# Identity and prefix made on GpSimd, another load order, scores of a tile in two banks, one bias row, and another order of the engines' work

### Which function is being tuned?

```python
def reference(x, ctx, ...):                                   # x, ctx: (32, 64, 128) f32
    x = x + retention(layernorm(x), ctx, ctx)                 # 16 heads of 8, rotary, decay, causal
    x = x + bitlinear(gelu(bitlinear(layernorm(x), w1)), w2)  # 128 -> 512 -> 128
    x = x + attention(layernorm(x), ctx, ctx)                 # Wq, Wk, Wv, Wo with biases
    x = x + ffn(layernorm(x))
    return x

def bitlinear(x, w):        # both sides quantised
    s = clip(mean(abs(w)), 1e-5);  wq = clip(round(w / s), -1, 1) * s
    q = 127 / clip(max(abs(x), -1), 1e-5);  xq = clip(round(x * q), -128, 127) / q
    return xq @ wq.T

def ffn(x):                 # butterfly: 9 stages of 2x2 mixes over 512 features
    h = butterfly(x @ W_exp + b_exp, up_weights)
    h = butterfly(gelu(h + up_bias), down_weights)
    return h @ W_con + b_con + down_bias
```

### What was edited?

`ident` and `prefix` come from GpSimd instead of from memory. w1 and w2 are loaded ahead of the attention's context, and both are summed early. `ke` is made straight from PSUM with a bias per head group, three pieces on ScalarE and one on VectorE. The banks are dealt out anew; the scores of one tile fill two banks. bo and bv @ wo are added up once in a row. The last transposed weights are evacuated in halves by two engines. The lists of all engines are in a new order.

```diff
-    "x_pack": _columns(("x_tok", TILES * D), ("prefix", P)),
+    "x_pack": _columns(("x_tok", TILES * D)),
-    "ctx_pack": _columns(("ident", P), ("c_feat", TILES * P), ("wk", D), ("bk", 1), ("mask4", H4)),
+    "ctx_pack": _columns(("c_feat", TILES * P), ("wk", D), ("bk4", H4), ("mask4", H4)),
...
-            for name in ("k_pack", "x_pack", "q_pack", "ctx_pack", "w1_pack", "w2_pack", "dn_pack", "attn_pack"):
+            for name in ("k_pack", "x_pack", "q_pack", "w1_pack", "w2_pack", "ctx_pack", "attn_pack", "dn_pack"):
...
 # GpSimd
+            gp.wait_ge(ones_ok, 1)
+            nc.gpsimd.affine_select(prefix[:], ones[:], pattern=[[1, P]], compare_op=ALU.is_ge, fill=0.0, base=0,
+                                    channel_multiplier=-1).then_inc(tri_ok, 1)
+            nc.gpsimd.affine_select(ident[:], ones[:], pattern=[[1, P]], compare_op=ALU.is_equal, fill=0.0, base=0,
+                                    channel_multiplier=-1).then_inc(ident_ok, 1)
+            gp.wait_ge(tri_ok, 1)
+            nc.gpsimd.memset(prefix[0:S, S:2 * S], 0.0).then_inc(prefix_ok, 1)
...
             reciprocal_std(0, 1)
-            scale_far()
             compare_w2(0)
             reciprocal_std(1, 0)
             compare_w2(1)
             reciprocal_std(1, 1)
             join_w2()
-            add_far()
-            for s in range(1, 6):
+            for s in range(1, 7):
                 tree_up(s)
             reciprocal_std(2, 0)
-            tree_up(6)
+            scale_far()
             reciprocal_std(2, 1)
+            add_far()
             for s in range(1, 7):
                 tree_down(s)
             scale_up(0)
...
 # ScalarE
-            evacuate_k()
             rstd_diagonal(0)
-            spread_k(0)
             weight_sums(0)
+            weight_sums(1)
             rstd_diagonal(1)
-            spread_k(1)
             round_w1()
-            weight_sums(1)
-            spread_k(2)
             cast_w1()
-            spread_k(3)
             round_x(0)
             copy_x1(0)
             gelu(0)
+            spread_k(0)
             round_x(1)
+            spread_k(1)
             gelu(1)
...
-            evacuate_pt(1, 1)
+            evacuate_last_pt()
+            evacuate_dnrows()
 
             load_table(ACT.Gelu)
+            evacuate_wup()
             copy_x3(0)
-            evacuate_wup()
...
 # VectorE
             scale_w1()
-            apply_state(1, 1)
-            clip_w1()
+            weight_mean(1)
+            thresholds_w2()
             raw_statistics(1, 0)
             statistics(1, 0)
             centre_x(0)
             guard_variance(1, 0)
+            apply_state(1, 1)
+            clip_w1()
             measure_x(0)
             step_x(0)
             quantise_x(0)
-            weight_mean(1)
-            thresholds_w2()
             raw_statistics(1, 1)
             statistics(1, 1)
-            dequantise_x(0)
             centre_x(1)
             guard_variance(1, 1)
+            dequantise_x(0)
...
             divide_values(0)
+            evacuate_last_pt()
             invert_weights(1)
+            divide_values(1)
             raw_statistics(3, 0)
             statistics(3, 0)
             guard_variance(3, 0)
-            divide_values(1)
             normalise3(0)
-            evacuate_wdn()
             raw_statistics(3, 1)
             statistics(3, 1)
             guard_variance(3, 1)
             evacuate_xm(0)
             normalise3(1)
+            evacuate_wdn()
...
 # TensorE
             def residual_o(t):
 
                 pe.wait_ge(x2_copied, t + 1)
-                pe.wait_ge(a_sh, 3 + t)
-                nc.tensor.matmul(x3[t][:, 0:D], ident, x2[:, t], start=True, stop=False)
+                if t:
+                    pe.wait_ge(f_dnrows, 1)
+                nc.tensor.matmul(x3[t][:, 0:D], ident[:], x2[:, t], start=True, stop=False)
+                pe.wait_ge(a_row, 1)
+                nc.tensor.matmul(x3[t][:, 0:D], ones[0:1, :], bias_row[:], start=False, stop=False)
+
+            def sum_bias():
+
+                pe.wait_ge(loaded["attn_pack"], 16)
                 pe.wait_ge(d_rows, 32)
-                nc.tensor.matmul(x3[t][:, 0:D], ones[0:1, :], bo_row[:], start=False, stop=False)
-                nc.tensor.matmul(x3[t][:, 0:D], field["bv"].broadcast_to([P, P]), field["wo"], start=False, stop=False)
+                pe.wait_ge(w_mean, 1)
+                nc.tensor.matmul(bias_sum, field["bv"], field["wo"], start=True, stop=False)
+                nc.tensor.matmul(bias_sum, ones[0:1, 0:1], bo_row[:], start=False, stop=True).then_inc(a_bias, 1)
...
             states(1, 0)
-            project_k()
             residual_x(0)
             sum_dims(0, 0)
             weight_total(0)
+            weight_total(1)
+            sum_dims(0, 1)
             states(1, 1)
-            sum_dims(0, 1)
             residual_x(1)
             sum_dims(1, 0)
-            weight_total(1)
             sum_dims(1, 1)
-            keep_warm(0, 1)
+            project_k()
             transpose_xq(0)
             keep_warm(0, 2)
             hidden(0)
-            keep_warm(1, 1)
+            keep_warm(1, 2)
             transpose_xq(1)
             keep_warm(1, 2)
             hidden(1)
+            sum_bias()
             project_v()
-            pe.wait_ge(w_mean, 2)
-            keep_warm(6, 2)
             transpose_gq(0, 0)
             transpose_gq(0, 1)
             keep_warm(0, 2)
             ternary_out(0)
-            mix_down_near(0)
             keep_warm(0, 1)
             transpose_gq(1, 0)
             transpose_gq(1, 1)
-            mix_down_near(1)
+            up_low(0)
             ternary_out(1)
-            mix_down_near(2)
             transpose_xn(0)
-            mix_down_near(3)
+            up_low(1)
             project_q(0)
-            keep_warm(1, 2)
-            scores(0, 0)
-            scores(0, 1)
+            keep_warm(4, 1)
+            scores(0)
             transpose_xn(1)
-            up_low(0)
+            keep_warm(6, 1)
             project_q(1)
-            up_low(1)
-            scores(1, 0)
-            scores(1, 1)
+            residual_o(0)
+            scores(1)
             transpose_p(0, 0)
-            keep_warm(2, 2)
+            mix_down_near(0)
             transpose_p(0, 1)
             values(0, 0)
             transpose_p(1, 0)
-            residual_o(0)
+            mix_down_near(1)
             values(0, 1)
             transpose_p(1, 1)
+            mix_down_near(2)
+            mix_down_near(3)
             values(1, 0)
             project_o(0)
+            values(1, 1)
             residual_o(1)
-            values(1, 1)
+            transpose_up()
+            transpose_xm(0)
+            project_o(1)
+            up_mlp(0)
             down_low()
-            transpose_up()
-            project_o(1)
-            transpose_xm(0)
-            keep_warm(2, 1)
-            up_mlp(0)
+            transpose_xm(1)
             residual_m(0)
-            transpose_xm(1)
-            down_mlp(0, (0, 1))
             up_mlp(1)
-            down_mlp(0, (2, 3))
+            down_mlp(0, range(NC))
             residual_m(1)
             down_mlp(1, range(NC))
```

More of the change, by code:

```diff
@@ L76, in program @@
         ones = sb("ones", [P, P])
+        ident = sb("ident", [P, P])
+        prefix = sb("prefix", [P, P])
+        bias_row = sb("bias_row", [1, D])
         k_u = sb("k_u", [P, TILES, 2, D])
@@ L143, in program @@
         warm = sb("warm", [P, 1], BF16)
-        zero_vz, zero_oz, oz_ok, ones_ok, half_ok, warm_ok, scratch_ok = (
-            sem(n) for n in ("zero_vz", "zero_oz", "oz_ok", "ones_ok", "half_ok", "warm_ok", "scratch_ok"))
+        zero_vz, zero_oz, oz_ok, ones_ok, half_ok, warm_ok, scratch_ok, ident_ok, tri_ok, prefix_ok = (
+            sem(n) for n in ("zero_vz", "zero_oz", "oz_ok", "ones_ok", "half_ok", "warm_ok", "scratch_ok", "ident_ok",
+                             "tri_ok", "prefix_ok"))
         r_ku, r_k, r_kv, r_s, r_pr = ([sem(f"r_{n}{t}") for t in range(TILES)] for n in ("ku", "k", "kv", "s", "pr"))
@@ L162, in program @@
         t_gq, t_gt = ([sem(f"t_{n}{t}") for t in range(TILES)] for n in ("gq", "gt"))
-        a_kp, a_ks, a_ke, a_vp, a_vz, a_xn, a_tr, a_xt, a_q, a_qt = (
-            sem(f"a_{n}") for n in ("kp", "ks", "ke", "vp", "vz", "xn", "tr", "xt", "q", "qt"))
+        a_kp, a_ke, a_vp, a_vz, a_xn, a_tr, a_xt, a_q, a_qt, a_bias, a_row, a_half = (
+            sem(f"a_{n}") for n in ("kp", "ke", "vp", "vz", "xn", "tr", "xt", "q", "qt", "bias", "row", "half"))
         a_s, a_mx, a_sh, a_p, a_ptr, a_den, a_pv, a_rd, a_ot = (
@@ L186, in program @@
         wcon = field["wcon"].rearrange("p (c o) -> p c o", c=NC)
-        k0 = bank[6][:, 0:D]
+        k0 = bank[7][:, 0:D]
         state = [[bank[2 * t + j] for j in range(2)] for t in range(TILES)]
         retained = [bank[4 + t] for t in range(TILES)]
-        totals = bank[6]
-        k_proj = bank[7]
```

(166 more changed lines are left out.)

15 lines of the change are left out of this document (7 added, 8 removed).

### What does the profiler show before the change?

One profiled execution on the slowest core, in us unless ns is written; L12 is line 12 of the kernel. 1 busy time (PEld: TensorE's weight loads), 2 busy tenths in 40 slices (PEclk: granted clock), 3 DMA queues, 4 the chain that ended last, 5 costly groups with the idle time before them and its releaser, 6 DMA issues.

```text
span 56.4 us, 1038 instructions; the slowest of 8 cores (54.2 to 56.4 us)
## 1 busy us (share of the span) xinstructions
PE 45.5 (81%) x352; PEld 31.2 (55%) x356; DVE 30.7 (54%) x85; ACT 25.9 (46%) x66; POOL 30.7 (54%) x49
## 2 busy tenths in 40 slices
PE   3998797799990099999699889299999992799930
PEld 1331444769920036639593645287987971779820
DVE  0019999339941999706873999804530659520220
ACT  4507904989430414069436791980076005174300
POOL 6509988960069999740848869999910030300000
PEclk9999999999999755558999999999999999999999
DMA  0799989999600000000000000000000000000011
GB/s 0 191 236 162 246 262 324 307 304 327 234 17 0 0 0 12 0 6 0 0 0 0 0 6 0 0 12 0 0 0 0 0 0 6 0 0 12 0 46 46
DMA packets 1884, 3.89 MB, mean 69 GB/s; under 512 B 211, under 2 KB 854, under 8 KB 1878
## 3 DMA queue, kind: packets, MB, share of 16 engines
q1 hardware_dynamic: 1878, 3.82, 23.2%
HBM read 3.68 MB, written 0.13 MB: 68 GB/s over the span
## 4 chain that ended last, share of the span: by engine, by line
PE 45%; POOL 18%; DVE 15%; issue 9%; DMA 6%; ACT 2%; POOLq 0%
DMA k_pack_s<-k_pack_dram 6%; PE psum L906 6%; PE psum L1022 4%; POOL kv L286 4%; PE psum L1036 4%; PE psum L1123 4%; POOL rstd L297 4%; POOL mixed L351 4%; PE psum L1139 4%; POOL w_pos L305 3%; PE psum L1084 3%; DVE sh L794 2%; PE psum L1010 2%; PE psum L1045 2%; DVE nmax L791 2%
## 5 line engine op out<-in xcount | busy, mean ns | idle before, releaser
L906 PE MATMUL psum<-warm 128*128 128x512 bf16 x22 | 9.7, 562 | 1.0 <-DVE warm L622 0.9
L297 POOL TENSOR_TENSOR rstd<-veps,neg_half 128x1 f32<-128x1 f32 x8 | 4.5, 557 | 10.0 <-DVE veps L673 9.7
L906 PEld LDWEIGHTS psum<-warm 128*128 128x128 bf16 x26 | 3.2, 129 | 3.4 <-issue 2.2
L927 PE MATMUL psum<-pr,dg 128*128 128x128 f32 x32 | 4.4, 280 | 0.7 <-ACT dg L438 0.7
L927 PEld LDWEIGHTS psum<-pr,dg 128*128 128x128 f32 x32 | 4.0, 192 | 1.4 <-issue 1.4
L913 PE MATMUL psum<-kv,x_pack_s 128*128 128x512 f32 x8 | 3.9, 616 | 0.6 <-DVE kv L636 0.6
L479 ACT ACT_TABLE_LOAD x3 | 3.8, 1283 | 0.8 <-PEq L1312 0.7
L532 ACT ACTIVATE pt<-psum 128x512 f32<-128x512 f32 x3 | 1.8, 597 | 4.6 <-PE psum L1022 4.6
L807 DVE RECIPROCAL rden<-psum 128x128 f32<-128x128 f32 x2 | 1.9, 958 | 3.7 <-PE psum L1036 3.7
L305 POOL TENSOR_SCALAR w_pos<-w_pack_s,above 128x512 bf16<-128x512 f32 x1 | 1.6, 1581 | 3.7 <-DVE below L696 3.7
L565 ACT ACTIVATE gt<-psum,b_up 128x128 f32<-128x128 f32 x8 | 2.3, 368 | 2.5 <-PE psum L1123 2.5
(11 more groups left out here) (137 smaller groups left out, 113.8 us busy)
## 6 DMA issues: line engine op xcount, KB each, us to landing
tree_pack_s<-tree_pack_dram SPq DMA_DIRECT2D x1, 1016.0 KB, 9.1
w_pack_s<-w_pack_dram SPq DMA_DIRECT2D x2, 256.0 KB, 6.3
diag_pack_s<-diag_pack_dram SPq DMA_DIRECT2D x1, 512.0 KB, 10.1
up_pack_s<-up_pack_dram SPq DMA_DIRECT2D x1, 268.0 KB, 9.6
dn_pack_s<-dn_pack_dram SPq DMA_DIRECT2D x1, 260.0 KB, 6.6
ctx_pack_s<-ctx_pack_dram SPq DMA_DIRECT2D x1, 258.5 KB, 5.2
k_pack_s<-k_pack_dram SPq DMA_DIRECT2D x1, 256.0 KB, 3.3
attn_pack_s<-attn_pack_dram SPq DMA_DIRECT2D x1, 193.0 KB, 7.0
```

Of the source, the lines that this page charges most:

```text
L297: nc.gpsimd.tensor_tensor(rstd[:, n, one], veps[:, n, one], neg_half[:, one], ALU.pow).then_inc(rstd_ok[n], 1)
L906: nc.tensor.matmul(bank[b], warm[:].broadcast_to([P, P]), warm[:].broadcast_to([P, 512]), start=True, stop=True)
L927: last = nc.tensor.matmul(retained[t][:, 0:D], dg[:, t], pr0[:, t, d], start=False, stop=(d == HD - 1))
```

### How long did it take before?

| what | value |
|---|---|
| time, median of 3 | 58.49 us |
| profiled execution: its own time | 58.23 us |
| its span on the slowest core (core 2) | 56.4 us, cores 54.2 to 56.4 |
| busy on core 2: PE / PEld | 45.5 us (81%) / 31.2 us (55%) |
| busy on core 2: DVE / ACT / POOL | 30.7 (54%) / 25.9 (46%) / 30.7 us (54%) |
| chain that ended last: PE / POOL / DVE / issue / DMA | 45 / 18 / 15 / 9 / 6% |
| core 2: mean granted clock | 0.940 |
| warming matmuls, 22 of them | 9.7 us of PE's busy time |
| GpSimd's longest waits | 9.7 us in 4 waits for a guarded variance, 3.7 us for w2's thresholds |

### What was expected?

One long chain through GpSimd, VectorE and TensorE was taken to set the end. Gains of 2.5 + 1.5 + 0.8 + 0.6 less 1.1 made 4.3 us, so 58.5 would become 54.2 us, range 52.4 to 56.8.

### Did it help?

Slower: a run takes 4.5% more time than it did.

The changed kernel took 61.74 us (median of 4 runs, 60.83 to 63.62) against 58.70 us before in the same series: 1.045 times as long, 95% interval 1.025 to 1.064.

A forecast was written before the change was run, and what follows sets the result against it.

The forecast's parts named there:

- The early gain: Ternary layer: w2's thresholds made before the tile's statistics start gelu(0) near 16.0 instead of 18.47 us, gaining 2.5 us.
- The clock term in the sum: First third: a TensorE idle shorter than 2.89 us spares the slowest cores most of the half-clock period, gaining 1.5 us.
- From the attention to the end TensorE is nearly always busy: Attention to end: TensorE has almost no idle time; removing the bias product from its work there gains 0.8 us.
- the moved mix matmuls: Four calls of about 0.5 us move from ternary layer into attention, up_low the other way: near zero.
- 1.1 us lost in the last stretch: Between the two up_mlp calls: down_low, 1.16 us, leaves the reciprocal's shadow and lands there, losing 1.1 us.
- The 0.6 us for the copy of w_dn: Between the two normalisations: the copy of w_dn leaves the path, gaining 0.6 us.
- The 0.8 us of the bias product: In residual_o on TensorE: two matmul groups of about 0.4 us disappear, gaining 0.8 us.
- The rival: Attention's tail: TensorE waits, clock halves for 5 us on some core, costing about 4 us: 58.3 us; no separate chance.

### Why was the prediction wrong?

**The early gain was right and under-sized.** The forecast had gelu(0) of the ternary layer begin at 16.0 us in place of 18.47, a gain of 2.5 us from making w2's thresholds early. It began at 15.25 on the slowest core: 3.2 us (on core 0, 15.28 in place of 18.08). The scores began at 24.51 in place of 30.20 us, 5.7 us ahead.

**The clock term in the sum, 1.5 us for the old fall, came.** Before the change the clock of the slowest core fell at 19 us, and its scores began at 30.20 us; on core 0, whose clock never fell, they began at 27.95. So that fall had cost 2.2 us, and it vanished.

**The step that failed is "From the attention to the end TensorE is nearly always busy".** On it the forecast put the moved mix matmuls at "near zero", and its sum has no clock term for what lies behind them. But TensorE was busy only 3.06 of the 4.80 us before 28.3 us and 1.07 of the 3.40 us before 46.4 us, and two new falls came, on all eight cores. This is the main cause of the slower time: with ten warming matmuls put into the idle stretches around the attention's first scores and ten ahead of the last layer, and no order undone, the clock stayed at 2.4 GHz (0.993 to 1.000 mean on each core) and the kernel took 55.68 us, not 61.74. The falls cost about 6 us; the new kernel without them gains 2.8 us by the medians on the 58.46 us of the kernel before in that series (ratio 0.944). The first ten alone gave 58.30 us, the ten ahead of the last layer alone 58.94.

By stage, on the slowest core of each profile, and on core 0 before, whose clock never fell:

| from, to | before | before, core 0 | after | after, with 20 warming matmuls |
|---|---|---|---|---|
| span's start to scores(0) | 30.20 | 27.95 | 24.51 | 25.05 |
| scores(0) to up_mlp(0) | 18.17 | 18.17 | 21.88 | 18.90 |
| up_mlp(0) to the last copy's start | 5.81 | 5.81 | 10.89 | 6.85 |

The falls cost 3.0 us in the second row and 4.0 us in the third (after less the last column). The 0.5 us of the first row lie between cores: core 0 with the twenty matmuls has 24.33 us there. The page "TensorE: Matmul & The Clock Gate" of the Trainium skill, in its section "What's actually happening", says that "the default state is throttled, and activity releases the throttle". The trace agrees: from 28.3 to 34.0 us TensorE was busy 5.47 of 5.70 us at a granted 0.51, and then the clock came back (0.93 from 34.0 to 43.0 us).

**Why TensorE was short of work.** The mix matmuls of the butterfly, four times about 0.5 us, had stood ahead of the scores and went behind them. The residual for tile 0 was put ahead of the scores of tile 1 and there waited 1.25 us for a copy that stands behind the first softmax exponential on ScalarE. Before 46.4 us `down_low` (1.16 us) had filled the wait for the last reciprocal and norm, and left, and the statistics of tile 0 now stood behind the second division on VectorE. The program has 26 warming matmuls before (the trace shows 22 of them) and 21 after, and behind the ternary layer five became two. Giving back the late five, at nearly the old places, left the time at 62.12 us. So it is the idle stretches of the new order, not the three missing matmuls, as far as that run goes. Which of the moved calls matters most was not tried one by one.

**The held scores are no second cause of any size.** Putting the scores of tile 1 ahead of that residual gave 1.043 of before against 1.045; with the twenty warming matmuls in both, at full clock, 0.9425 against 0.944. In the profile with both falls it shortened the stretch from the first scores to up_mlp(0) by about 1 us (20.6 against 21.7 us, mean of eight cores).

**The order by itself gave less than forecast.** At full clock on both sides, core 0 before and core 0 with the twenty warming matmuls, the last copy begins at 51.93 and at 50.08 us: 1.85 us, where the terms of the sum other than the clock add up to 2.8. The scores come 3.6 us earlier, but the stretch from there to up_mlp(0) grew by 0.73 us and the last one by 1.04. One cost was not in the sum: the sixteen score matmuls of tile 0, now in two banks, run 0.66 + 0.17 + 0.66 us on TensorE, where in four banks they took 0.79. How much of the 0.73 us is theirs, no run isolates.

**`down_low` was sized right**: 1.1 us lost in the last stretch was forecast; at full clock the stretch grew by 1.04 us (6.85 against 5.81).

**The 0.6 us for the copy of w_dn was not there.** It left the path between the two normalisations but stands ahead of the copy of the second transposed tile: at full clock the chain shows it for 0.69 us between `down_low` and the second up_mlp. The 0.8 us of the bias product were not isolated by a run; its two matmul groups are absent from residual_o in the new trace.

**The rival had the mechanism**, TensorE waits in the attention's tail and the clock falls for 5 us on some core, 58.3 us. What came was two falls on every core, the second alone some ten us long on the slowest, and the chance given for slower was 0.04. With the clock held, the changed kernel lies at 55.68 us, inside the 52.4 to 56.8 us that were given: the sum, with its clock term of 1.5 us, was then off by 1.5 us, and the new falls added 6.

### What carries over to other kernels?

When a chain gets shorter or calls leave a stretch, list TensorE's busy time by stretch for the new order. Where a stretch becomes sparse, work out also what the sum would be if the work right behind it ran at half clock. Warming matmuls belong to an order, not to a kernel: after each reordering put them anew into the idle time in front of the next dense stretch. There they cost next to nothing: from the first scores to up_mlp(0) it took 18.91 us with six of them added and 18.90 us with sixteen, though the chain runs through twelve of the sixteen, 1.3 us for each six, where TensorE had waited before. A clock that already falls on some cores before a change is a warning for the other sparse stretches too: here the old fall was cashed in, 2.2 us, and two new ones took 6 us.

### What was not expected of the hardware?

- The clock fell with no long gap after the change: the longest idle times of TensorE in the stretches before the two falls were 1.25 and 1.34 us. Before the change it had also run through 2.59 busy of 4.10 us (44.3 to 48.4 us, core 2) with no fall behind it. And in the kernel before, cores 0 and 2 had the same idle of TensorE up to the second xq transpose, 2.88 and 2.89 us: on core 2 the clock fell at 19 us, on core 0 never. The same program fell for different lengths on different cores: behind the second sparse stretch core 0 was back after three to four slices, core 1 after eight.
- GpSimd's affine select of 128x128 f32 took 0.29 us, and both matrices were done at 1.78 us, two us before the first data.
- Eight score matmuls in two banks took 0.66 us, and the second eight of the tile followed after a further 0.17 us; before, all sixteen in four banks took 0.79 us together. From the first score matmul of tile 0 to the first maximum it is 1.56 us after (26.07 - 24.51) and 0.73 us before (30.93 - 30.20). The rows of TensorE, two of core 1 after and one of core 2 before:

```profile
24.51 0.66 PE L1046 MATMUL psum<-ke,q_t 32*64 32x256 f32 x8 [0.24 <-ACT q_t L534]
25.34 0.66 PE L1046 MATMUL psum<-ke,q_t 32*64 32x256 f32 x8 [0.17 <-PE psum L1046]
...
30.20 0.79 PE L1010 MATMUL psum<-ke,q_t 32*64 32x256 f32 x16
```
